# Another order of the units of four token streams on TensorE

**Profiler page.** How to read it: one execution, slowest core, us unless ns; L and a number is a source line. 1 busy time by engine, 2 the same in 40 slices (tenths; PEclk the granted TensorE clock), 3 DMA queues, 4 the chain that set the end, 5 groups by cost and what they waited for, 6 DMA issues and landing times. The chain is left out here.

```text
span 4713.6 us, 77034 instructions
## 1 busy us (share of the span) xinstructions
PE 4326.2 (92%) x26706; PEld 3339.1 (71%) x26706; DVE 2794.0 (59%) x8055; ACT 2512.6 (53%) x5146; POOL 1641.7 (35%) x1799
## 2 busy tenths in 40 slices
PE   3899999999999999899999999999989879999999
PEld 1566666676666676667676666666666579999999
DVE  4466666766666667576766666676655333333333
ACT  1466666666665666566656566666655323333333
POOL 2133333323232323232323333333321145555555
PEclk8799999999999999899999899999988789999999
DMA  8500000000000000000000000000000022222220
GB/s 160 88 10 11 10 10 10 10 10 12 9 12 9 12 9 15 7 15 9 12 9 13 13 12 10 10 10 10 11 10 9 11 67 46 60 71 69 70 65 20
DMA packets 159000, 122.10 MB, mean 26 GB/s; under 512 B 63807, under 2 KB 150358, under 8 KB 158614
## 3 DMA queue, kind: packets, MB, share of 16 engines
q1 hardware_dynamic: 123990, 80.19, 7.8%
q0 software_dynamic: 34624, 36.92, 3.0%
HBM read 76.75 MB, written 74.58 MB: 32 GB/s over the span
## 5 line engine op out<-in xcount | busy, mean ns | idle before, releaser
L748 ACT ACTIVATE probs<-bank_a 128x384 f32<-128x384 f32 (+2 forms) x1728 | 691.1, 452 | 575.9 <-PE bank_a L844 344.7
L1091 DVE TENSOR_REDUCE neg_max<-bank_v 128x1 f32<-128x352 f32 (+3 forms) x1728 | 778.4, 492 | 266.5 <-PE bank_v L819 152.2
L614 POOL TENSOR_TENSOR rstd<-ve,pow_half 128x3 f32<-128x3 f32 x128 | 111.2, 868 | 1621.2 <-DVE ve L1030 1620.8
L819 PE MATMUL bank_v<-heads_t 50*128 50x352 f32 (+4 forms) x1728 | 423.7, 421 | 108.8 <-DVE neg_max L1091 77.7
L844 PE MATMUL bank_a<-heads_t 50*128 50x384 f32 (+3 forms) x1728 | 417.4, 408 | 73.6 <-ACT probs L748 59.1
L862 PE MATMUL bank_o<-probs,v 128*32 128x384 f32 (+3 forms) x3456 | 482.5, 520 | 2.4 <-ACT sums_t L753 0.2
L819 PEld LDWEIGHTS bank_v<-heads_t 50*128 50x128 f32 (+1 forms) x1728 | 217.6, 200 | 344.0 <-DVE neg_max L1091 198.7
L970 PE MATMUL bank_a<-ffn_x,w_ffn 128*128 128x384 f32 x1600 | 378.9, 370 | 7.2 <-ACT heads_t L737 7.1
L844 PEld LDWEIGHTS bank_a<-heads_t 50*128 50x128 f32 (+1 forms) x1728 | 225.4, 201 | 223.6 <-ACT probs L748 155.3
L979 PE MATMUL bank_v<-w_down,hid 128*128 128x192 f32 x1920 | 369.7, 345 | 5.1 <-DVE hid L1236 3.5
L1236 DVE TENSOR_TENSOR hid<-bank_v,silu 128x384 f32<-128x384 f32 x320 | 176.4, 556 | 321.4 <-ACT silu L764 277.5
(11 more groups left out here) (226 smaller groups left out, 8737.3 us busy)
## 6 DMA issues: line engine op xcount, KB each, us to landing
xs_dram<-zeros SPq DMA_DIRECT2D x29, 780.0 KB, 19.2
rows<-xs_dram SPq DMA_DIRECT2D x232, 96.0 KB
out_tokens<-h_z SPq DMA_DIRECT2D x32, 288.0 KB, 2.3
rows<-xs_dram SPq DMA_DIRECT2D x232, 33.5 KB
raw<-in_w SPq DMA_DIRECT2D x8, 512.0 KB, 4.2
raw<-in_w SPq DMA_DIRECT2D x16, 256.0 KB, 5.3
sofar<-out_tokens,token POOLq DMA_INDIRECT x232
out_tokens<-res,token POOLq DMA_INDIRECT x232
```

Source lines behind the costliest of these rows:

```text
L748: act.activation(probs[:, n % NPROBS, i, lo:T], empty("score", k, g, kt, i)[:, lo:T], ACT.Exp, scale=DHS[k] ** -0.5).then_inc(a_free, 1)
L819: mm = pe.matmul(bank[:, 0:keys], heads_t[k][r:r + rows, b, tile[t]], heads_t[k][r:r + rows, 6 + b, 0:keys], start=True, stop=(k == 0))
L1091: dve.tensor_reduce(neg_max[k][g % 2][:, t, at:at + 1], bank[:, 0:keys], AX.X, ALU.max, negate=True).then_inc(v_free, 1)
```

**Old kernel.**

| | before |
|---|---|
| time, median of 3 | 4707.66 us |
| the profiled execution's own time | 4715.41 us |
| its span | 4713.6 us |
| mean granted TensorE clock | 0.926 |
| TensorE busy | 4326.2 us (92%) |
| VectorE busy | 2794.0 us (59%) |
| ScalarE busy | 2512.6 us (53%) |
| GpSimd busy | 1641.7 us (35%) |

**Task.**

```python
h = concatenate([tok(x), txt(x_txt)], axis=1)           # 32 x 384 x 192
h = h + attn0(layernorm(h))      # 12 heads of 16, rope, softmax, two kinds of rows
h = h + ffn0(layernorm(h))       # 5 experts, all computed, 2 weighted:
#   y = einsum(silu(xf @ gate[e]) * (xf @ up[e]), down[e]);  out = sum(y * comb)
h = h + attn1(layernorm(h))      # 6 heads of 32, low rank, causal
h = h + ffn1(layernorm(h))       # 8 experts with a capacity, gathered rows
```

**Patch.** The string for a pair of images is replaced by another with the same number of each letter. No unit, no tile and no count of banks changes; which bank a unit gets follows from its place. `ORDER_OF_ONE` is as before.

```diff
-ORDER = ("zzyzxzzzzyzyzzyyzxxzxxyzzxyxzxyzxyyxzxyyyzyxzzzzzzxxxyzyzzxzzzzxzzzzxzyzxzzzxzzxxzzzxxyz"
-         "yxxyxxzzxxxzyyzxzxyxzxxxyyxwxzxxyxxzzxzxxxzxzzxxzxxxzxwzxxwxxzxxzxzzxxwzzxxzxxxzxzyzzxxx"
-         "zyyzxxzxxyzxzzzzxzyzxxzzzzyzzzzyxxzxzzyyyxzxyzxwyyzzxzxzwxxzxxxxzzxxzzxxxyxxzxxzxxzzxxyy"
-         "xxxzxyxxzyxxxzzwxxyxzxyxyyzxzyxxxxyxwxxxxxyxyxxx")
+ORDER = ("zzxzyzzzyyzzyzzzxxzyzxxzyzxxyzxyyyzxyyxxywxzzyzzzzxxzyzxzyzzzzzxzxzzzzxzyzxzzzxzzxxzxxwxx"
+         "zzxxzzxxxxxzxxzxxzxzxyyxxzxxxxzwyxxxzxwxyyzxxxyzxyyxxyxxzzxxxzzxxzxxzzxzzzxxxzzxxxzxzyzx"
+         "zxxzxyzxxzzyzzzzzzzzxzzxzzyzxzzzzxzxxwzxzxzzyxzzxxzxxwxxzxzxzzxxxzyxxzyxxxzxyyzyyyyxxzw"
+         "yxxxxxzxxyyxxwxzyxzxyyxxxyyyzzxyxxxxyxxyyxxxxxxxx")
```

More of the change, by code:

```diff
@@ L53 @@
                 "zzxxzxxyxxxzxzxyzxxxxyxxwxxxxzxxyxxxzzxxyxxxwzyxzxxxxzyywyxxxxxxxxxx")
-ORDER = ("zzyzxzzzzyzyzzyyzxxzxxyzzxyxzxyzxyyxzxyyyzyxzzzzzzxxxyzyzzxzzzzxzzzzxzyzxzzzxzzxxzzzxxyz"
-         "yxxyxxzzxxxzyyzxzxyxzxxxyyxwxzxxyxxzzxzxxxzxzzxxzxxxzxwzxxwxxzxxzxzzxxwzzxxzxxxzxzyzzxxx"
-         "zyyzxxzxxyzxzzzzxzyzxxzzzzyzzzzyxxzxzzyyyxzxyzxwyyzzxzxzwxxzxxxxzzxxzzxxxyxxzxxzxxzzxxyy"
-         "xxxzxyxxzyxxxzzwxxyxzxyxyyzxzyxxxxyxwxxxxxyxyxxx")
+ORDER = ("zzxzyzzzyyzzyzzxxzyzxxzyzxxyzxyyyzxyyxxywxzzyzzzzxxzyzxzyzzzzzxzxzzzzxzyzxzzzxzzxxzxxwxx"
+         "zzxxzzxxxxxzxxzxxzxzxyyxxzxxxxzwyxxxzxwxyyzxxxzyxyyxxyxxzzxxxzzxxzxxzzxzzzxxxzzxxxzxzyzx"
+         "zxxzxyzxxzzyzzzzzzzzxzzxzzyzxzzzzxzxxwzxzxzzyxzzxxzxxwxxzxzxzzzxxxzyxxzyxxxzxyyzyyyyxxzw"
+         "yxxxxzxxyyxxwxzyxzxyyxxxyyyzzxyxxxxyxxyyxxxxxxxx")
 STREAM_OF_NORM = (0, 2, 2, 3)
```

**Forecast.** The prediction took TensorE to set the pace in the token streams, so only its idle time and granted clock could yield gains. Waits gave 35 us and the clock nothing: 4708 - 35 = 4673 us, between 4590 and 4745 us.

**Effect.** Run time stayed within half a per cent, down by 0.23%.

The changed kernel takes 4695.5 us (median of 34 runs, 4677.16 to 4715.0) against 4707.03 us for the kernel before in as many runs. The ratio is 0.9977, with a 95% interval of 0.9968 to 0.9987. The difference of 11.5 us is smaller than the spread of either kernel.

The account below looks back on a forecast made before the run.

Parts of the forecast that it names:

- the side: Whole kernel: faster than before, given 0.56, against 0.15 for the same and 0.29 for slower.
- Idle time of TensorE as the source of the gain: Token streams: dense units between attention units win a quarter of 137 us of maxima and exponential waits, some 35 us.
- The clock, put at nothing for want of a reason in the rows: Token streams: lower clock worth some 240 us, not moved one way by the order; adds nothing, widens the range.
- one gain for the loop and the ends alike: Token streams, some 3,400 us: a single gain of some 35 us, with no separate term for loop or ends.
- the sum: Whole kernel: 4708 - 35 = 4673 us, with the sparse stage and the loop's two turns (15.1 us) unchanged.
- the rival: Pair ends: eight x units wait for ScalarE; with denser y runs, 2 us net lost per 16 pairs, 4740 us; slower 0.29.

**Why the prediction had the side right and the size wrong.**

The forecast was 35 us less and the measured gain is 11.5 us. The main cause of this outcome: the new order gains some 26 us in the loop (the body of 14 images that runs twice) and loses some 32 us when it stands at the ends (the shorter bodies ahead of the loop and behind it), each in time at the lower clock. The prediction put the ends and the clock at nothing.

**Idle time of TensorE as the source of the gain: missed.** The prediction took a quarter of 137 us of waits for maxima and exponentials as won, 35 us, because dense units would stand between attention units. The loop did become shorter, by 24.8 us in the two traces (3138.5 to 3113.7 us), so the size for the loop was near, by luck. The reason given was not: the wait for maxima did not fall (77.7 to 79.9 us), the one for exponentials fell by 28 us, and waits for GpSimd rose from 7 to 46 us. All idle time of TensorE in the loop together fell by 15.7 us (194.1 to 178.4), and even this does not show as time where the clock is allowed for. The loop less half of its time at 1.2 GHz lasts 2926.9 us before and 2927.7 after, and pairs of images of the two orders with equal time at 1.2 GHz last the same within 1.2 us.

**The clock, put at nothing for want of a reason in the rows, and one gain for the loop and the ends alike: this step failed.** The two orders differ in how long TensorE is granted 1.2 in place of 2.4 GHz, and about half of that time is lost. In the loop a pair of images has 30.1 us of it before and 25.6 us after. Ahead of the loop the mean clock goes from 0.84 to 0.80, with 38 us more at 1.2 GHz and 14.6 us more time, and behind it from 0.77 to 0.74, with 24 us more at 1.2 GHz and 8.7 us more time. So the loop gains and the ends lose. With the new order in the loop alone the kernel took 4679.6 us, 26 us less than before; with it at the ends alone 4738.3 us, 32 us more; with both, 4695.5 us. The two add up to a loss of 6 us and the measured sum is a gain of 11.5, so the sizes hold within some 18 us, the sign of each without doubt.

**What the prediction left out: the table loads of ScalarE.** They don't stand among the groups that the page shows, and dense units between exponentials looked free. Silus between exponentials cost two loads of 1283 ns, one for each direction. The old order makes 280 loads in the loop, the new one 224, because more Silus share a load. With the 64 loads of the whole kernel put back, by one short Silu for each image at another place than in the old order, the changed kernel took 4740.7 us, 45 us more. With Silu replaced by a function that needs no other table the old order took 4617.2 us and the new one 4700.2 us. So the old order loses some 92 us to its table changes and the new one nothing that shows (its ratio to the kernel before is 0.9977 with them and 0.9978 without). The new order is worse by 83 us where there are no table changes, and wins only because it loses so much less to them. What a load costs hangs on where it stands: 64 more of them cost the new order 45 us, and taking all of its own away gave nothing. The Trainium skill, "ScalarE: Activation LUTs", in "What ACT_TABLE_LOAD costs", gives about 1283 ns for a load and some 1380 ns of drain with it; the trace agrees with the first. The trace has no such time for the second in this switch of the kernel before (start and duration in us), where the load begins 0.03 us after the Silus end and the exponential as soon as the load is done:

```profile
1200.83 1.28 ACT L764 ACT_TABLE_LOAD   x1 [0.18 <-PE bank_a L970]
1202.12 0.96 ACT L764 ACTIVATE silu<-bank_a 128x384 f32<-128x384 f32 x2
1203.11 1.28 ACT L748 ACT_TABLE_LOAD   x1
1204.40 0.87 ACT L748 ACTIVATE probs<-bank_a 128x384 f32<-128x384 f32 x2
```

**How a load becomes lost time: mostly by the clock.** Without its loads the old loop is 87 us shorter; TensorE's idle time there falls by 25 us (194 to 169), its busy time for the same 18,536 matmuls by 62 us, as the clock goes from 0.93 to 0.95 and the time at 1.2 GHz from 423 to 297 us. That a particular load delays TensorE and lets the clock fall is argued from these sums, and no run shows it for a single load.

**The ends: missed by the sum, half seen by the rival.** The forecast of the other side took eight units of stream x in a row at the end of a pair to cost 2 us for each of 16 pairs. In the loop no such cost shows with Silu. Without table changes it does: the loop with the new order lasts 3092.3 us against 3051.4, and 29 us of the 41 stand even when half of the time at 1.2 GHz is taken off, which is 2 us for each of 14 pairs. Whether the eight units of x make them, no run shows. At the ends, where the streams are fewer, the part ahead of the loop took 361.7 to 368.3 us in the five kernels that have the new string there and 350.5 to 351.8 us in the three that have the old one, and the part behind it 305.1 to 312.6 us against 294.7 to 302.1 us, with and without table changes.

**The range** of 4590 to 4745 us held the time. The side was right with a share of luck, since one part of the change gains and the other loses about as much. The gain was forecast three times too large (35 us against 11.5).

**Left open:** what starts the stretch of 14 to 24 us at the lower clock that the new order has in nearly every pair. In the old order, which has more time at 1.2 GHz in all, that time comes in pieces of 3 to 10 us, but for one of 17 us. Table loads do not start the long stretch: without any it is still there, 14 to 27 us long. With dense units moved ahead it came 6 to 9 us earlier and lasted 20.5 us, with one dense unit in its last third; that run changed the table loads and the waits as well (4785.0 us).

**What to carry to other kernels.**

When an order of units is searched, count the switches between activation functions of different tables, and try the units that need the same one side by side: each of the 64 loads put back cost 0.7 us of the whole (45 / 64), though ScalarE is busy for half of the span only. Their number alone does not give their cost, as the new order lost nothing to the loads that it has; a run without any table change tells what an order pays for them. Cut the span where the program's bodies meet before judging one order for all of them: here the fastest kernel with Silu uses one string in the loop and another at the ends. Read the clock of each part beside its time, and compare repeated bodies within one trace, which shows what the clock alone makes.

**What the runs showed of the hardware that was not expected.**

- The same instructions of one pair of images took from 218.1 to 226.6 us in one execution, with 20.5 to 37.5 us at 1.2 GHz: each microsecond at the lower level cost about half a microsecond.
- TensorE stayed at 0.50 of its clock for 24 us while it was busy for 23.88 of them; a fall can outlast the idle time ahead of it (1.3 of 7 us) by far.
- One more table switch for each image, 64 loads of 1.28 us on an engine that is busy for half of the span, cost 45 us of the whole, and removing 280 loads from the old loop gave 87 us. Removing all loads from the kernel with the new order gave nothing (4695.5 and 4700.2 us).
